# Four buffers of scan states instead of three, and the gate's projection moved into its own section

## What was changed

- h has four buffers, and GpSimd makes the products two slots ahead instead of one; B is fetched two slots earlier to go with it, with a fetch of its own at position 49 for the first slots of the next section.
- sres has one buffer. The gate's projection (res0 to res3) runs in the section that it gates, at positions 10 to 17, after the previous section's y was gated; its silu runs at position 41 of that section, beside silu_x of the next one.
- The next section's transposes and input projection move from positions 10 to 20 to positions 18 to 27.
- Of the four exponentials made ahead of position 42, two lie in hn as before; the other two lie in the PSUM banks pA in place of hnT, and wait for earlier scans.
- The modulation rows and the last batch's x1 lie in other memory (h and w_in).

```diff
 NM = 8
-HB, ZB = 3, 2
+HB, ZB = 4, 2
...
     ln1=-29, ln1b=-28, ln1_rs=-26, ln2a=-23, ln2b=-23, ln2s=-22, ln2sb=-22, ln2_rs=-19, hn=-6, hnb=-4, hxm=21, hx=25, move=8,
-    hnT0=10, hnT0_out=11, hnT1=11, hnT1_out=12,
-    in0=12, in0b=13, in0_out=14, in1=14, in1b=15, in1_out=16, in2=16, in2b=17, in2_out=18, in3=18, in3b=19, in3_out=20,
-    res0=20, res0b=21, res0_out=22, res1=22, res1b=23, res1_out=24, res2=24, res2b=25, res2_out=26, res3=26, res3b=27,
-    res3_out=28,
+    hnT0=18, hnT0_out=19, hnT1=18, hnT1_out=20,
+    in0=20, in0b=21, in0_out=22, in1=22, in1b=22, in1_out=23, in2=23, in2b=24, in2_out=25, in3=25, in3b=26, in3_out=27,
+    res0=64 + 10, res0b=64 + 11, res0_out=64 + 12, res1=64 + 12, res1b=64 + 12, res1_out=64 + 14, res2=64 + 14,
+    res2b=64 + 14, res2_out=64 + 16, res3=64 + 16, res3b=64 + 16, res3_out=64 + 17,
...
     conv2=34, conv2b=35, conv2c=36, conv2_out=37, conv3=37, conv3b=38, conv3c=39, conv3_out=40,
-    silu_x=41, silu_g=41, dr=43, drb=44, dr_out=45, bc=45, bcb=46, bc_out=47, dt0=47, dt0_out=48, ct=48, ct_out=49,
+    silu_x=41, silu_g=64 + 41, dr=43, drb=44, dr_out=45, bc=45, bcb=46, bc_out=47, dt0=47, dt0_out=48, ct=48, ct_out=49,
...
-PRE_FILLS = ("hnT0", "hnT1", "in0", "in1", "in2", "in3", "res0", "res1", "res2", "res3", "conv0", "conv1", "conv2",
-             "conv3", "dr", "bc", "dt0", "ct", "dt1", "dt2", "dt3", "yd0", "yd1", "yd2")
+PRE_FILLS = ("hnT0", "hnT1", "in0", "in1", "in2", "in3", "conv0", "conv1", "conv2", "conv3", "dr", "bc", "dt0", "ct",
+             "dt1", "dt2", "dt3", "yd0", "yd1", "yd2", "res0", "res1", "res2", "res3")
+NGATE = 4
...
         xs = sb("xs", [P, KI, TL])
-        sres = sb("sres", [P, 2, KI, TL])
+        sres = sb("sres", [P, KI, TL])
...
             steps = []
-            for k, at in ((0, 64 * (S + 1) + pos),) + (((S + 1, pos),) if S >= 0 else ()) + ((S + 2, pos - 64),):
+            for k, at in ((0, 64 * (S + 1) + pos),) + (((S + 1, pos),) if S >= 0 else ()) + (((S, pos + 64),) if S > 0 else ()) + ((S + 2, pos - 64),):
...
                 self.hx = place(flat3(du[:, 0, :, :]), p, JC)
-                self.x1 = place(flat3(sres[:, 0, :, :]), p, JC)
+                self.x1 = place(flat3(w_in[:, :, :]), p, JC)
...
                 self.r_T = place(flat3(hnT[:, :, :]) if late else flat3(x_t[:, :, :]), p % 2, KD)
-                self.g = h[:, 2 if late else 0, :, at:at + CH]
+                self.g = h[:, 1 if late else 0, :, at:at + CH]
...
         block = ctx.enter_context(nc.Block())
-        modflat = sres[:, :, :, :].rearrange("p a k l -> p (a k l)")
+        modflat = h[:, 2:4, :, :].rearrange("p a k l -> p (a k l)")
...
             S, e = i // NS, KI * (i % NS) + dt - AHEAD
-            if S == NSEC - 1 or not 0 <= e < 4:
+            if S == NSEC - 1 or not 0 <= e < 2:
                 return pA[dt % 2][:, :]
-            return (hn if e < 2 else hnT)[:, :, :].rearrange("p a c -> p (a c)")[:, e % 2 * TL:(e % 2 + 1) * TL]
+            return hn[:, :, :].rearrange("p a c -> p (a c)")[:, e * TL:(e + 1) * TL]
...
             fetch_b(1)
+            fetch_b(2)
...
                     if pos % 8 == 5:
-                        if 2 <= (i + 3) // 2 < SLOTS // 2:
-                            fetch_b((i + 3) // 2)
+                        if (i + 5) // 2 < SLOTS // 2 and (i + 5) // 2 % (NS // 2) > 0:
+                            fetch_b((i + 5) // 2)
...
                             fetch_c((i + 1) // 2)
+                    if pos == 49 and S + 1 < NSEC:
+                        fetch_b((S + 1) * NS // 2)
...
                     gp.wait_ge(s_du, 2 * S + pr + 1)
+                if i in (2, 3) and pr == 0:
+                    gp.wait_ge(s_modw, 16)
...
                     pre(step, k)
-            product(0, 0)
-            product(0, 1)
+            for i in range(2):
+                product(i, 0)
+                product(i, 1)
...
                         post(step, piece)
-                    if i + 1 < SLOTS and p in (0, 2):
-                        product(i + 1, p // 2)
+                    if i + 2 < SLOTS and p in (0, 2):
+                        product(i + 2, p // 2)
...
                     wait(act, s_scan, KI * i + dt - 1)
+                elif e < 2:
+                    act.wait_ge(s_pp, filled(S + 1, "hnT1"))
                 else:
-                    act.wait_ge(s_pp, filled(S + 1, "hnT1" if e < 2 else "res3"))
+                    act.wait_ge(s_scan, KI * i + dt - 3)
...
                         act.wait_ge(s_pp, filled(k - 1, "res3"))
-                    if k > 1:
-                        act.wait_ge(s_scan, 64 * (k - 2) + AHEAD + 4)
...
                     act.wait_ge(s_pp, filled(k, b))
-                    if k == 0:
-                        act.wait_ge(s_modw, 16)
-                    wait(act, s_gt, JT * (k - 1))
-                    nc.scalar.copy(sres[:, k % 2, kk, :], bank_of(k, b)[:, :]).then_inc(s_ppf, 1)
+                    wait(act, s_gt, JT * k)
+                    nc.scalar.copy(sres[:, kk, :], bank_of(k, b)[:, :]).then_inc(s_ppf, 1)
...
                         nc.scalar.activation(xs[:, :, :], xs[:, :, :], ACT.Silu).then_inc(s_xs, 1)
+                        if k == 1:
+                            exp_and_ln()
...
                     act.wait_ge(s_ppf, emptied(k, "res3"))
-                    nc.scalar.activation(sres[:, k % 2, :, :], sres[:, k % 2, :, :], ACT.Silu).then_inc(s_sres, 1)
-                    if 0 < k < 3:
+                    nc.scalar.activation(sres[:, :, :], sres[:, :, :], ACT.Silu).then_inc(s_sres, 1)
+                    if k == 1:
...
                 nc.vector.tensor_tensor(yg_s[:, :, at], pp[lt % 2][:, :].rearrange("p (k t) -> p k t", k=KI),
-                                        sres[:, S % 2, :, at], ALU.mult).then_inc(s_gt, 1)
+                                        sres[:, :, at], ALU.mult).then_inc(s_gt, 1)
...
                 if lt < 2:
-                    pe.wait_ge(s_ppf, fills_before(min(S + 2, NSEC)))
+                    pe.wait_ge(s_ppf, fills_before(S + 2) - NGATE if S + 1 < NSEC else fills_before(NSEC))
...
                     pe.wait_ge(s_hn, 2 * k + 2)
-                    wait(pe, s_gt, JT * (k - 1))
...
                         fill(name)
+                        if part:
+                            wait(pe, s_gt, JT * k)
...
                             pe.wait_ge(s_gt, JT * (NSEC - 1))
+                            pe.wait_ge(s_ppf, fills_before(NSEC))
...
                             pe.wait_ge(s_gt, JT * (NSEC - 1))
+                            pe.wait_ge(s_ppf, fills_before(NSEC))
...
                     for kk in ((0, 1), (2, 3))[part % 2]:

```

## The program it belongs to

```python
xr = h @ in_proj_w                                   # 256 -> 2 x 512
xs, res = (xr[..., :D_INNER], xr[..., D_INNER:])     # input and gate
xs = silu(causal_depthwise_conv(xs, conv_w, conv_b))
xp = xs @ x_proj_w                                   # dr, B, C
delta = softplus(dr @ dt_proj_w + dt_proj_b)
# for each of 16 states n, and each of 512 channels d:
#   h[t] = exp(delta[t] * A[d, n]) * h[t-1] + delta[t] * xs[t] * B[t, n]
#   y[t] += h[t] * C[t, n]
y = (y + xs * D) * silu(res)
return y @ out_proj_w + residual
```

## Where the time went without the edit

| | before |
|---|---|
| median of 3 runs | 1202.64 us (1194.78 to 1205.7) |
| profiled execution | 1204.33 us, span 1202.5 us |
| VectorE (DVE) busy | 1033.0 us, 86% |
| GpSimd (POOL) busy | 940.5 us, 78% |
| TensorE (PE) busy | 930.7 us, 77% |
| ScalarE (ACT) busy | 703.0 us, 58% |

### Profiler output for the unedited kernel

One profiled execution on the slowest core, in us unless ns is written; L12 is line 12 of the kernel. 1 busy time (PEld: TensorE's weight loads), 2 busy tenths in 40 slices (PEclk: granted clock), 3 DMA queues, 4 the chain that ended last, 5 costly groups with the idle time before them and its releaser, 6 DMA issues.

```text
span 1202.5 us, 13986 instructions
## 1 busy us (share of the span) xinstructions
PE 930.7 (77%) x4280; PEld 625.0 (52%) x4280; DVE 1033.0 (86%) x1306; ACT 703.0 (58%) x1148; POOL 940.5 (78%) x578
## 2 busy tenths in 40 slices
PE   4857874797578796897789797997779786677778
PEld 1334433543454465654565455654665455565666
DVE  2578997999899989999899989999899989999710
ACT  1535575456655576466766567566866486457342
POOL 5078979997999589797988779797998789788200
PEclk8977987898789798998889988998899898989799
DMA  5022301220133302230132411320122412421011
GB/s 148 23 63 88 84 28 40 98 83 24 44 107 117 114 33 70 89 105 24 53 104 83 147 37 60 106 100 30 40 103 71 134 55 71 158 71 36 1 44 35
DMA packets 64827, 87.79 MB, mean 73 GB/s; under 512 B 15722, under 2 KB 52590, under 8 KB 63726
## 3 DMA queue, kind: packets, MB, share of 16 engines
q1 hardware_dynamic: 61570, 86.89, 22.4%
q10 hardware_dynamic: 3184, 0.02, 0.2%
HBM read 70.80 MB, written 16.09 MB: 72 GB/s over the span
## 4 chain that ended last, share of the span: by engine, by line
PE 32%; DVE 22%; POOL 19%; issue 18%; ACT 6%; DMA 1%; ACTq 1%; DVEq 0%; SPq 0%; POOLq 0%
POOL h L568 8%; DVE h L951 7%; DVE y L961 6%; PE pH L1169 5%; PE pq L1339 4%; POOL z L577 3%; PE pq L1326 3%; PE pp L1273 3%; DVE hm L1003 3%; POOL delta L610 3%; PE pp L1242 2%; PE pp L1255 2%; PE pY L1177 2%; POOL du L614 1%; PE pA L1326 1%
## 5 line engine op out<-in xcount | busy, mean ns | idle before, releaser
L568 POOL TENSOR_TENSOR h<-du,b_bc 128x1024 f32<-128x1024 f32 x256 | 604.7, 2376 | 99.0 <-PE pH L1169 58.2
L686 ACT ACTIVATE pA<-delta,A_c 128x512 f32<-128x512 f32 x484 | 332.4, 691 | 260.9 <-DVE h L951 259.2
L1169 PE MATMUL pH<-ident,h 128*128 128x128 f32 x1536 | 257.2, 298 | 102.5 <-DVE y L961 74.9
L951 DVE TENSOR_TENSOR_SCAN h<-pA,carry,h 128x512 f32<-128x512 f32 x244 | 306.7, 1271 | 15.1 <-ACT pA L686 14.9
L951 DVE TENSOR_TENSOR_SCAN h<-pA,h 128x512 f32<-128x512 f32 x240 | 288.0, 1211 | 34.4 <-ACT pA L686 27.9
L961 DVE SCALAR_TENSOR_TENSOR y<-pH,C_t,y 128x512 f32<-128x512 f32 x384 | 279.9, 729 | 22.6 <-PE pH L1169 21.9
L1169 PEld LDWEIGHTS pH<-ident,h 128*128 128x128 f32 x1536 | 197.3, 153 | 185.6 <-DVE y L961 117.0
L577 POOL TENSOR_TENSOR z<-h,c_bc 128x512 f32<-128x512 f32 x128 | 169.3, 1322 | 15.0 <-DVE h L951 15.0
L1242 PE MATMUL pp<-hnT,w_in 128*128 128x512 f32 x248 | 126.3, 607 | 7.7 <-ACT y L822 3.7
L1177 PE MATMUL pY<-ident,z 128*128 128x128 f32 x512 | 87.7, 299 | 42.8 <-POOL z L577 42.7
L1255 PE MATMUL pp<-xpre,diag_w 128*128 128x512 f32 x224 | 111.5, 611 | 0.0
(11 more groups left out here) (214 smaller groups left out, 1264.1 us busy)
## 6 DMA issues: line engine op xcount, KB each, us to landing
b_bc<-brow_d SPq DMA_DIRECT2D x64, 512.0 KB, 3.7
c_bc<-crow_d SPq DMA_DIRECT2D x64, 128.0 KB, 4.0
yg_d<-yg_s SPq DMA_DIRECT2D x7, 1024.0 KB, 4.2
yg_c<-yg_d SPq DMA_DIRECT2D x12, 512.0 KB, 5.8
w<-in_L_ffn_W SPq DMA_DIRECT2D x8, 512.0 KB, 3.9
x_t<-in_L_attn_x SPq DMA_DIRECT2D x7, 512.0 KB, 4.2
hx_d<-x_t SPq DMA_DIRECT2D x7, 512.0 KB, 2.9
hx_c<-hx_d SPq DMA_DIRECT2D x12, 256.0 KB, 5.9
```

Of the source, the lines that this page charges most:

```text
L568: gp.tensor_tensor(h[:, i % HB, two, :], du[:, S % 2, two, :], b_bc[:, i // 2 % 2, i % 2:i % 2 + 1, :].to_broadcast((P, 2, TL)), ALU.mult) ...
L686: nc.scalar.activation(exp_place(i, dt), delta[:, S % 2, dt, :], ACT.Exp, scale=A_c[:, dt, n:n + 1]).then_inc(s_dA, 1)
L951: nc.vector.tensor_tensor_scan(h[:, i % HB, dt, :], exp_place(i, dt), h[:, i % HB, dt, :], first, ALU.mult, ALU.add).then_inc(s_scan, 1)
L1169: last = nc.tensor.transpose(pH[(NV * j + lt) % 2][:, dt * P:(dt + 1) * P], h[:, j % HB, dt, lt * P:(lt + 1) * P], ident[:, :])
```

## Forecast, written ahead of the run

VectorE was taken to set the pace in the scan loop. From 1202.6 us, 3.9 and 2 were removed and 4.7 and 2 added, giving 1203.4 us; the prediction was 1203 us, range 1190 to 1214 us.

## Measured

New time over old: 1.0162, so slower.

| | before | after |
|---|---|---|
| median, first measurement (4 runs each) | 1199.74 us | 1219.32 us |
| ratio, 95% interval | | 1.0162 (1.009 to 1.0234) |
| profiled execution, span | 1204.33 us, 1202.5 us | 1224.08 us, 1222.3 us |
| VectorE busy | 1033.0 us | 1032.9 us |
| mean granted clock of TensorE | 0.899 | 0.885 |

What follows compares the result with a forecast made beforehand.

Steps and rivals of the forecast that it cites:

- VectorE's 65 us of idle time: Scan loop, 100 to 1080 us: VectorE sets the pace and is idle for only some 65 of the 980 us.
- TensorE's work in the middle sections: Middle sections: it keeps its amount and roughly its place, the gate going ahead of the transposes; no time was counted.
- VectorE's 3.9 us of waits for GpSimd's products go: Scan loop: the fourth buffer lets GpSimd make products earlier, which removes 3.9 us of VectorE's idle time.
- Perhaps 2 us of the waits for TensorE go: Scan loop: GpSimd's weighted last tile comes earlier, removing perhaps 2 us of VectorE's waits for TensorE.
- The exponentials that wait for one scan more cost nothing: Exponentials losing their place in hnT wait one scan more, but VectorE's layernorm work follows that scan; nothing was counted.
- Two early products at the head cost 4.7 us: Head: two more products precede GpSimd's small power for the next section's statistics, at 2.34 us each; 4.7 us added.
- The last section's gate costs 2 us: Last section: silu and two table loads keep ScalarE from exponentials for 4.5 us, half hidden by two in hand; 2 us added.
- Most of GpSimd's 57.3 us of waits for a free buffer turn into waits elsewhere: Scan loop: GpSimd stays tied to VectorE by layernorm statistics and to ScalarE by softplus, so most buffer waits move elsewhere.
- The rival named: If GpSimd's lateness delays TensorE's transposes, up to 19.8 and 3.9 us go, 6.7 are added: about 1186 us; over 1% faster, chance 0.2.
- The chance given to over 1% slower: Whole kernel: slower by over 1% was given chance 0.2, against 0.6 for within 1%.

## Review

### Why the prediction was wrong

**The main cause.** The measured loss was 19.6 us by the medians of the first measurement, and a ratio of 1.0133 or 16 us in a second one with more runs. With five tiny operations of the expert's selection replaced by others of the same size in both kernels (the expert is then always the fourth), the changed kernel was only 4.9 us slower (1195.47 against 1190.53 us). So some 11 to 15 us of the loss, most of it, hang on those operations; the second ratio's interval, 1.0077 to 1.0188, is wide enough to make that 4 to 18. A second pair says the same: with fewer early products and no gate projection in the last section the changed kernel still took 1.0125 times the time before, and with the selection replaced as well it stood 2.7 us above the kernel before treated alike. In the change's profile one of them, a tensor-scalar operation on eight numbers, took 6.72 us: it began while GpSimd was in a product and ended 0.02 us after the last of GpSimd's operations in an unbroken run. GpSimd ran until it had no free buffer (its next product waited 5.06 us for one). VectorE's operations follow in program order, so the scans stood. TensorE waited 5.37 us for VectorE, its granted clock over the next stretch was 0.83 where it had been 0.93, and eight matmuls behind it took 6.48 us in place of 3.67.

By the Trainium skill (SBUF — State Buffer, section "Who interferes with whom"), tensor_scalar can run in a mode that takes the port pair which VectorE shares with GpSimd when its operands meet that mode's conditions, the one that comes second blocks fully, and tensor_reduce never contends on this chip. The trace agrees: the selection's tensor-reduce operations took 0.12 to 0.15 us wherever they stood. The same section of the Trainium skill says that the first to issue holds the pair for the whole instruction. The 6.72 us span the end of one GpSimd operation and three whole ones, so here the wait lasted through a run. Other waits of the same operation did end with the GpSimd operation that it met, as one of 0.88 us in the same profile. That the port pair is what the operation waits for is the Trainium skill's account; the runs show only when it waits.

**The step that failed: the sum had no term for it.** The prediction looked for gain and loss in VectorE's 65 us of idle time alone, and put TensorE's work in the middle sections at nothing because it keeps its amount and roughly its place. The waits of the selection were in the profile before: the tensor-scalar operations of the selection took 12.7 us in all, one of them 5.97 us (minimum, median and maximum of its line, in ns):

```profile
L1097 DVE TENSOR_SCALAR sel<-sel x4: 220/421/5967, 384.8 to 1148.0; 1x8 f32<-1x8 f32 x4
```

They count as busy time, so the tables of waits, which are what the prediction read, do not have them. The kernel before itself gains 10.5 us when these operations are replaced. In the change they took 16.5 us in one profile and 20.4 in another. That direct growth of 4 to 8 us is the smaller part. How the rest can come is seen in the one section that lost most: TensorE had nothing to do for 5.37 us, its mean clock was lower, and VectorE's waits for it there were 8.6 us in place of 1.9. Six profiles of the change or of parts of it with the gate moved give the price of one long wait: the seventh of the eight sections took 142.3 to 143.9 us with it and 135.6 to 137.2 without, the fifth 144.2 to 145.1 with it and 139.5 to 141.3 without, against 135.4 and 141.0 in the kernel before.

**"VectorE's 3.9 us of waits for GpSimd's products go": right.** From 100 to 1080 us there was none left.

**"Perhaps 2 us of the waits for TensorE go": wrong in sign.** They grew from 19.8 to 33.1 us. With the selection's waits out of both kernels they grew only from 20.2 to 25.2.

**"The exponentials that wait for one scan more cost nothing": not far off.** VectorE's waits for exponentials from 100 to 1080 us grew from 41.7 to 44.9 us; no run takes these exponentials alone.

**"Two early products at the head cost 4.7 us": right for the wait, too much for the time.** VectorE's wait for the small power on GpSimd grew from 5.36 to 9.95 us, but about 2 us came back by the end of the first section, which is 2.6 us longer than before. With the lead of two slots begun only after the fourth slot the wait was 5.69 us and the section as long as in the change (142.4 against 142.3 us); with the gate moved and a lead of one slot throughout it took 138.1, with the buffers and the lead of two alone 144.8. So the lead costs that section some 3 to 5 us, and starting it four slots later saves nothing.

**"The last section's gate costs 2 us": too small.** ScalarE's silu and its table load left VectorE waiting 3.79 us where it had waited 0.57, which is 3.2 us alone. The gate's projection on TensorE, which the sum left out, came at the lower clock at that place: its first two matmuls took 2.05 us, where four of the first section took 1.88 us. In the profiles the last section is 6.2 us longer with the change. When its gate is left out it is 3.1 us longer in one profile and 0.3 us shorter in another, in which the lead of two slots also begins later; so the gate costs some 3 to 6.5 us. Half of the silu was to be hidden by exponentials in hand; a gelu with its own loads follows at once and had used that cover.

**"Most of GpSimd's 57.3 us of waits for a free buffer turn into waits elsewhere": wrong.** They grew to 80.3 us, and its waits for VectorE's statistics went from 50.0 to 46.3 us, so none of it moved there. That GpSimd's own waiting is no gain to be had was right. What was missed is that a GpSimd that is differently placed meets VectorE's small operations at other points.

**The other side.** The rival named was a faster end, near 1186 us, by way of TensorE's transposes. It did not come: VectorE's waits for them grew. The chance given to over 1% slower was 0.2, with no mechanism named for it.

**What stays open.** Which part of the change makes the long waits more frequent, and whether an operation that has to wait gets in at once or late. The gate moved alone gave 1.0056 and a profile with one wait of 6.71 us; the buffers alone gave 1.003 and a profile with none over 1.73 us; the change had one of 5.78 and one of 6.72 us, and in another profile two of 6.72. The traces point to the gate. In the fifth and seventh sections the first tensor-scalar operation started 0.38 to 0.40 us before the end of a GpSimd product in the two kernels with the gate in its old place, and it took 0.42 to 0.43 us all four times. In the six profiles with the gate moved it started 0.83 to 0.87 us before that end, and it took 0.87 to 0.91 us five times and 6.7 us seven times. So the place within GpSimd's product differs between the kernels, but at the same place both outcomes occur, to the few hundredths of a microsecond that a trace can tell. No run moved that operation alone, and single profiles differ.

### What to carry to other kernels

Look for tiny operations with long durations in the busy time, by minimum, median and maximum of a line: here a 0.2 us operation that sometimes took 6.7 us was waiting for another engine. It waited until that engine ran out of buffers, with three buffers (6.71 us) as with four (6.72 us). Between engines in lockstep it is worth trying such operations in a form that showed no such wait (here a reduce or a reciprocal, where the mathematics allows it: the replacements here gave up the choice of the expert), or at a place where the other engine pauses; the second was not tried. A work item moved one section later is paid in the last section, where nothing is left to trade it against: here 3 us or more.

### What the runs showed of the hardware

- A tensor-scalar operation of VectorE on eight numbers took 0.19 us to 6.72 us, and those over 0.4 us ended within 0.05 us after the end of a GpSimd operation; reductions and reciprocals on one or eight numbers took 0.12 to 0.19 us. So did the tensor-scalar operation on a single number, at 0.13 to 0.14 us. A form with two SBUF tensors, on 256 elements per partition, took 0.47 us and up to 2.60 us.
- The waiting operation did not always get its turn at the boundary between two GpSimd operations. In the change one outlasted three boundaries and one, of 0.88 us, got in at the first. The seven waits of 6.7 us in the profiles all ended when GpSimd had no free buffer left, and it then waited 5.04 to 5.07 us for one.
- In the 50 us from a wait of 6.72 us TensorE's mean granted clock was 0.83 in place of 0.93, so a stall of VectorE can be paid a second time: of a section's growth of 8.3 us, the growth of the selection's longest operation (6.72 against 2.97 us) is only 3.8.
